# Own statistics between units of the value projection, four fc1 tiles ahead of the last transposes, closing steps in quarters, gamma loaded sooner

## What was changed

`own_stats(2)` moves from ahead of the value projection to behind its first four units (j = 0, block 2), `own_stats(3)` from j = 2 to j = 3; the sums now go to `r_rep[b]`, so that those of block 1 can be made ahead of `own_finish(0)`. Four fc1 tiles of the first half are multiplied ahead of `hid_t(7)`, in place of two. The first tile of each down stage takes banks 4 to 7 first, and the waits for `h_ev` stand behind the first tiles that don't need them. Gamma gets the place of `pt[3]` and is loaded at the start of the second down stage. For row 7 the last multiplications, squares, scalings, additions and stores are cut into four pieces of 1,024 columns in place of two of 2,048.

```diff
 def f_fc1(lc, h):
-    return lc + 2 * h if lc < 2 else 2 * lc + h
+    return lc + 4 * h if lc < 4 else 2 * lc + h
...
-    pt = [at(f"pt{s}", [128, H], F32, o * KB) for s, o in enumerate((80, 96, 64, 48))]
-    gam = at("gam", [128, H], F32, 176 * KB)
+    pt = [at(f"pt{s}", [128, H], F32, o * KB) for s, o in enumerate((80, 96, 64, 176))]
+    gam = at("gam", [128, H], F32, 48 * KB)
...
+    def pieces(i):
+        n = 4 if i == 7 else 2
+        w = H // n
+        return [(u, slice(w * u, w * u + w)) for u in range(n)]
...
         def own_stats(bi):
             t.wait_ge(st_var, bi)
             t.wait_ge(own_sum, bi - 1)
-            t.matmul(psp[:, 0], onf[:], m_rep[:], start=True, stop=True)
+            t.matmul(psp[:, 0], onf[:], r_rep[bi - 2][:], start=True, stop=True)
...
         t.wait_ge(s_onf, 16)
-        own_stats(2)
         for j in range(4):
...
-                if j == 2 and b == 2:
-                    own_stats(3)
+                if b == 2 and j in (0, 3):
+                    own_stats(2 if j == 0 else 3)
...
         t.wait_ge(ht_ev, 16)
-        fc1(0, 0)
-        fc1(1, 0)
+        for lc in range(4):
+            fc1(lc, 0)
         hid_t(7)
         t.wait_ge(ht_ev, 32)
-        fc1(0, 1)
-        fc1(1, 1)
-        for lc in range(2, 16):
+        for lc in range(4):
+            fc1(lc, 1)
+        for lc in range(4, 16):
...
-        def down_tile(n, kcs, tile_k0, is_start, is_stop, free):
+        def down_tile(n, kcs, is_start, is_stop, free, order=range(8)):
             wait_tile(n)
             w = wf[ring_slot(n)]
-            for tc in range(8):
+            for tc in order:
...
+        banks_first = (4, 5, 6, 7, 0, 1, 2, 3)
         up(0)
-        t.wait_ge(h_ev, 64)
...
-                down_tile(T_DA + 6 * fb + q, kcs, 0, q == 0, q == 5, free_a)
+                if fb == 0 and q == 2:
+                    t.wait_ge(h_ev, 64)
+                down_tile(T_DA + 6 * fb + q, kcs, q == 0, q == 5, free_a,
+                          banks_first if fb == 0 and q == 0 else range(8))
         up(1)
-        t.wait_ge(h_ev, 128)
...
-                down_tile(T_DB + 3 * fb + q, kcs, 0, q == 0, q == 2, free_b)
+                if fb == 0:
+                    t.wait_ge(h_ev, (64 + 16, 64 + 32, 64 + 44)[q])
+                down_tile(T_DB + 3 * fb + q, kcs, q == 0, q == 2, free_b,
+                          banks_first if fb == 0 and q == 0 else range(8))
+        t.wait_ge(h_ev, 128)
...
         def own_sums(b, u):
             v.wait_ge(x_ld[b], 64)
-            v.wait_ge(r_rdy, 2 + b)
             f = slice(256 * u, 256 * u + 256)
-            v.reduce_sum(m_rep[:, f], xc[b][:, :, f].rearrange("p c t -> p t c"), axis=AX.X)
+            v.reduce_sum(r_rep[b][:, f], xc[b][:, :, f].rearrange("p c t -> p t c"), axis=AX.X)
...
                 if k == 0:
+                    v.wait_ge(r_rdy, 2 + b)
                     ins = v.tensor_add(t_rep[:], sq[0][:, 0], sq[0][:, 1])
...
+        own_sums(1, 0)
         own_finish(0)
-        own_sums(1, 0)
         own_sums(1, 1)
...
-            for u in range(2):
-                f = slice(2048 * u, 2048 * u + 2048)
-                v.wait_ge(z_gam, 2 * i + u + 1)
+            for u, f in pieces(i):
+                v.wait_ge(z_gam, 2 * i + (u + 1 if i < 7 else 1 + u // 2))
...
-                    if j == 0 and b == 2 and tc == 0:
+                    if j == 1 and b == 2 and tc == 0:
                         own_sd(0)
-                    if j == 1 and b == 3 or j == 2 and b == 2:
-                        own_square(1, 8 * (j - 1) + 2 * tc)
-                        own_square(1, 8 * (j - 1) + 2 * tc + 1)
+                    if j == 2:
+                        own_square(1, 8 * (b - 2) + 2 * tc)
+                        own_square(1, 8 * (b - 2) + 2 * tc + 1)
...
-        w_half(7, 0)
-        w_half(7, 1)
+        for u in range(4):
+            w_part(7, u)
...
         y.wait_ge(f_mm, F_UB + 64)
         for tc in range(8):
             load_pa(0, tc)
+        y.dma_start(gam[:], gam_d[0:1, :].broadcast_to([128, H])).then_inc(g_ld, 16)
...
         load_pt(0)
-        y.dma_start(gam[:], gam_d[0:1, :].broadcast_to([128, H])).then_inc(g_ld, 16)
         y.dma_start(bet[:], bet_d[0:1, :].broadcast_to([128, H])).then_inc(b_ld, 16)
```

More of the change, by code:

```diff
@@ L209, in build_program @@
     sv2 = at("sv2", [128, 8, 4], F32, 117 * KB + 256)
-    zs1 = at("zs1", [128, 8, 2], F32, 117 * KB + 384)
-    zs2 = at("zs2", [128, 8, 2], F32, 117 * KB + 448)
+    zs1 = at("zs1", [128, 8, 4], F32, 117 * KB + 384)
+    zs2 = at("zs2", [128, 8, 4], F32, 117 * KB + 512)
     onf = small("onf", [128, 128])
@@ L982, in z_stats @@
         def z_stats(i):
-            v.wait_ge(z_rdy, 2 * i + 2)
-            v.reduce_sum(e(i, 7), zs1[:, i], axis=AX.X)
+            v.wait_ge(z_rdy, 2 * i + len(pieces(i)))
+            v.reduce_sum(e(i, 7), zs1[:, i, 0:len(pieces(i))], axis=AX.X)
             v.drain()
@@ L988, in z_stats @@
             v.tensor_mul(e(i, 10), e(i, 9), e(i, 9))
-            v.wait_ge(z_sq, 2 * i + 2)
-            v.reduce_sum(e(i, 8), zs2[:, i], axis=AX.X)
+            v.wait_ge(z_sq, 2 * i + len(pieces(i)))
+            v.reduce_sum(e(i, 8), zs2[:, i, 0:len(pieces(i))], axis=AX.X)
             v.drain()
@@ L1016, in dve @@
         v.wait_ge(yb_ld, 16)
-        for u in range(2):
-            f = slice(2048 * u, 2048 * u + 2048)
+        for u, f in pieces(7):
             v.wait_ge(w_rdy, 14 + u + 1)
@@ L1143, in act @@
         for h in range(2):
-            for lc in range(2):
+            for lc in range(4):
                 lat_evict(f_fc1(lc, h), lc, h)
-        for lc in range(2, 16):
+        for lc in range(4, 16):
             for h in range(2):
@@ L1176, in z_squares @@
         def z_squares(i):
-            for u in range(2):
-                f = slice(2048 * u, 2048 * u + 2048)
+            for u, f in pieces(i):
                 s.wait_ge(z_rdy, 2 * i + u + 1)
-                s.activation(junk2[u][:], pt[i % 4][:, f], AF.Square,
+                if i == 7 and u >= 2:
+                    s.wait_ge(z_sq, 2 * i + u - 1)
+                s.activation(junk2[u % 2][:, 0:f.stop - f.start], pt[i % 4][:, f], AF.Square,
                              accum_out=zs2[:, i, u:u + 1]).then_inc(z_sq, 1)
@@ L1189, in z_root, with w_part @@
             s.activation(c2[:, i, 12:13], c2[:, i, 11:12], AF.Sqrt, bias=epsc).then_inc(z_sd, 1)
-        def w_half(i, u):
-            f = slice(2048 * u, 2048 * u + 2048)
+        def w_part(i, u):
+            f = pieces(i)[u][1]
             s.wait_ge(z_c, i + 1)
@@ L1203, in act @@
             v_squares(i, (2, 3))
-            w_half(i - 1, 0)
+            w_part(i - 1, 0)
             v_root(i)
-            w_half(i - 1, 1)
+            w_part(i - 1, 1)
         z_squares(7)
         z_root(7)
-        w_half(7, 0)
-        w_half(7, 1)
+        for u in range(4):
+            w_part(7, u)
     def sp(y):
@@ L1282, in sp @@
             y.wait_ge(o_st[s], 64 if s < 3 else 32)
-        y.wait_ge(o_st7, 32)
+        y.wait_ge(o_st7, 64)
     with nc.Block() as blk:
```

## What the kernel has to compute

```python
def _layernorm(x, axis=-1, eps=1e-5):
    m = jnp.mean(x, axis=axis, keepdims=True)
    v = jnp.var(x, axis=axis, keepdims=True)
    return (x - m) / jnp.sqrt(v + eps)

def _L0_attn_ref(x, Wqkv, bqkv, Wo, bo):           # x (4, 2048, 4096), D = 1024, one head
    qkv = (jnp.einsum('bsc,cf->bsf', x, Wqkv) + bqkv).reshape(B, S, 3, d)
    q, k, v = (qkv[:, :, 0], qkv[:, :, 1], qkv[:, :, 2])
    attn = _softmax(jnp.einsum('bqd,bkd->bqk', q, k) / sqrt(d))
    return jnp.einsum('bqd,dc->bqc', jnp.einsum('bqk,bkd->bqd', attn, v), Wo) + bo

def _L0_ffn_ref(hs, gate_w, up_w, down_w, fc1_w, fc2_w, expert_w, ln_gamma, ln_beta):
    routing_weights, _ = jax.lax.top_k(hs @ gate_w, 2)
    shared_out = (jax.nn.relu(hs @ up_w) ** 2) @ down_w          # 4096 -> 8192 -> 4096
    moe_out = ((hs @ fc1_w) @ expert_w) * jnp.sum(routing_weights, -1, keepdims=True)
    return _layernorm(shared_out + moe_out @ fc2_w) * ln_gamma + ln_beta

x = x + _layernorm(_L0_attn_ref(_layernorm(x), Wqkv, bqkv, Wo, bo))
x = x + _layernorm(_L0_ffn_ref(_layernorm(x), ...))
```

## Where the time went without the edit

| | before |
|---|---|
| median of 3 runs | 3322.45 us (3322.18 to 3326.17) |
| the profiled execution: its time, its span | 3332.64 us, 3331.1 us |
| spans of cores 0 to 7 | 3320.6, 3328.9, 3322.2, 3331.0, 3331.1, 3323.0, 3301.9, 3294.9 us |
| mean granted clock of cores 0 to 7 | 0.980, 0.980, 0.979, 0.979, 0.978, 0.978, 0.988, 0.988 |
| PE busy | 3217.3 us (97%) |
| DVE, ACT busy | 630.1 us (19%), 481.7 us (14%) |
| waits of PE on L436, both | 11.1 us |
| chain that ended last | PE 85%, DMA 8%, DVE 3% |

### One profiled run, no edit

How to read it: one execution, slowest core, us unless ns; L and a number is a source line. 1 busy time by engine, 2 the same in 40 slices (tenths; PEclk the granted TensorE clock), 3 DMA queues, 4 the chain that set the end, 5 groups by cost and what they waited for, 6 DMA issues and landing times.

```text
span 3331.1 us, 37848 instructions; the slowest of 8 cores (3294.9 to 3331.1 us)
## 1 busy us (share of the span) xinstructions
PE 3217.3 (97%) x16184; PEld 1564.5 (47%) x16184; DVE 630.1 (19%) x1035; ACT 481.7 (14%) x703; POOL 137.0 (4%) x253
## 2 busy tenths in 40 slices
PE   6999999999989999999999999999999999999995
PEld 2367445854444444444444444444444444444442
DVE  3695100042730011000000000000000000011187
ACT  2122100122740000000000000000000000000066
POOL 1000000000000000000000000000000000000000
PEclk9987999999999999999999999999999999999998
DMA  9763474413692444444444555545544442899689
GB/s 162 121 112 51 74 116 77 71 32 101 225 223 46 76 76 76 76 76 76 76 76 101 102 101 101 102 101 101 101 89 89 89 89 39 184 209 203 196 232 213
DMA packets 68710, 371.82 MB, mean 112 GB/s; under 512 B 8000, under 2 KB 8384, under 8 KB 33984
## 3 DMA queue, kind: packets, MB, share of 16 engines
q0 software_dynamic: 35856, 258.03, 44.5%
q1 hardware_dynamic: 32688, 111.37, 10.4%
HBM read 545.60 MB, written 67.11 MB: 184 GB/s over the span
## 4 chain that ended last, share of the span: by engine, by line
PE 85%; DMA 8%; DVE 3%; issue 1%; DVEq 1%; ACT 1%; SPq 0%; POOL 0%; ACTq 0%; POOLq 0%
PE psp L588 36%; PE psp L664 26%; PE psp L402 8%; PE psp L411 6%; DMA out<-xs 3%; DMA pb_d<-stb 2%; PE psp L710 2%; PE psp L537 2%; PE psp L516 2%; PE psp L458 1%; DMA xc<-xb 1%; PE psp L564 1%; DMA out<-pt 1%; DMA xs<-xn 1%; DVEq L749 1%
## 5 line engine op out<-in xcount | busy, mean ns | idle before, releaser
L588 PE MATMUL psp<-hid,wf 128*128 128x512 bf16 x5120 | 1110.2, 380 | 1.2 <-DVE hid L861 1.2
L588 PEld LDWEIGHTS psp<-hid,wf 128*128 128x128 bf16 x5120 | 501.8, 98 | 607.7 <-issue 6.9
L664 PE MATMUL psp<-wf,hb 128*128 128x512 bf16 x3456 | 747.7, 379 | 4.4 <-DVE stb L937 2.8
L664 PEld LDWEIGHTS psp<-wf,hb 128*128 128x128 bf16 x3456 | 338.0, 98 | 412.9 <-issue 5.8
L928 DVE TENSOR_TENSOR hb<-rl 128x512 bf16<-128x512 bf16 x128 | 54.4, 425 | 1494.9 <-ACT rl L1157 1494.9
L664 PE MATMUL psp<-wf,moe 128*128 128x512 bf16 x1024 | 222.3, 379 | 1.6 <-DVE hb L928 1.6
L402 PE MATMUL psp<-xc,w 128*128 128x512 bf16 x896 | 204.3, 391 | 8.0 <-DVE xc L729 8.0
L1157 ACT ACTIVATE rl<-psp 128x512 bf16<-128x512 f32 x128 | 76.4, 597 | 919.2 <-PE psp L588 919.2
L664 PEld LDWEIGHTS psp<-wf,moe 128*128 128x128 bf16 x1024 | 100.1, 98 | 122.7 <-issue 2.1
L402 PEld LDWEIGHTS psp<-xc,w 128*128 128x128 bf16 x896 | 88.9, 100 | 122.9 <-issue 32.0
L710 PE MATMUL psp<-wc,hb 128*128 128x512 bf16 x640 | 139.3, 379 | 3.0 <-DVE pt L948 3.0
(11 more groups left out here) (146 smaller groups left out, 1548.5 us busy)
## 6 DMA issues: line engine op xcount, KB each, us to landing
wf<-Wup POOLq DMA_DIRECT2D x64, 1024.0 KB, 8.9
wf<-Wf POOLq DMA_DIRECT2D x32, 1024.0 KB, 9.0
wf<-WdA POOLq DMA_DIRECT2D x32, 1024.0 KB, 9.0
xc<-xb POOLq DMA_DIRECT2D x16, 1024.0 KB, 49.9
xs<-xn SPq DMA_DIRECT2D x8, 2048.0 KB, 11.0
out<-xs SPq DMA_DIRECT2D x8, 2048.0 KB, 16.3
pa_d<-sta SPq DMA_DIRECT2D x64, 256.0 KB, 6.3
wf<-WdB POOLq DMA_DIRECT2D x16, 1024.0 KB, 12.5
```

The source lines that it names most:

```text
L588: mm = t.matmul(psp[:, f % 4], w[:, 128 * c:128 * c + 128], x[:, c] if nk == 32 else x[:, c, 512 * h:512 * h + 512], start=(c == 0), stop= ...
L664: mm = t.matmul(psp[:, tc], src[:, c, 128 * tc:128 * tc + 128], w[:, 512 * k:512 * k + 512], start=(is_start and k == 0), stop=(is_stop an ...
```

## Expected

The prediction took TensorE to bound the kernel; gains of 11 (statistics), 4 (fc1 tiles), 3 (`hb`), 3 (the end) and 1 us (gamma) made 22 us, so 3300 us, range 3262 to 3309.

## Measured

Change in run time: -0.42%.

The whole change takes 3307.75 us (median of 6 runs, 3304.56 to 3310.48), beside 3322.31 us for the kernel before (6 runs, 3316.46 to 3326.17): the ratio is 0.9958, 95% interval 0.9947 to 0.9969, so 14.6 us (0.44%) faster. The profiled execution took 3304.56 us, its slowest core 3303.0 us.

The account below looks back on a forecast made before the run.

Parts of the forecast that it names:

- idle time of TensorE taken away shortens the chain nearly one for one: Rule for nearly every place the change touches, as TensorE stands idle there for another engine.
- The statistics: Float32 statistics matmuls: both waits for VectorE's running sum should go, 11.1 us in two places.
- The 0.81 clock: Low clock in the value projection, some 30 us on cores 0 to 5; near 3268 us without it, chance one in three.
- the likeliest case: Over the whole kernel: the low clock from the value projection stays, and the time is 3300 us.
- Four fc1 tiles: Ahead of the last transposes: two more fc1 groups cover the 6.0 us wait for ScalarE's rows, counted as 4 us.
- The waits on `hb`: Two waits, 3.3 us, go as routed tiles and early hidden tiles come first; counted as 3 us.
- gamma: Its earlier load frees VectorE in the closing stage, where TensorE hardly waits: 1 us.
- The quarters: At the end: half the last 1.91 us square exposed, 2.29 us wait halved, last store halved; about 3 us together.
- the last store: At the kernel's end: the store is half as long, part of the roughly 3 us for the end.
- the sum of 22 us: Whole kernel: 11 + 4 + 3 + 3 + 1 = 22 us gained, so 3300 us.

## Afterwards

### Why the prediction was right about faster, and where its sum was off

The main cause of the measured 14.6 us is the move of the statistics. With that part alone in the kernel before, the time fell by 17.3 us (3303.98 beside 3321.24 us, ratio 0.9949, 0.9930 to 0.9968); with every other part but that one it did not fall at all (ratio 1.0005, 0.9983 to 1.0028). The prediction started from the rule that idle time of TensorE taken away shortens the chain nearly one for one. That held for the statistics. For the other parts it did not: their waits went as forecast, and others of the same size came in their place.

- **The statistics were to bring 11 us, their two waits.** They brought about 15: on cores at full clock the scores began at 655.5 us before and at 640.4 us after. The waits were counted rightly (11.1 us on most cores, up to 12.5). Left out was what follows an idle stretch. On the slowest core of before the granted clock is 0.50 in the later part of each wait and while the statistics matmuls behind it run, so these run at 1.2 GHz: those of the sums took 1.06 to 1.19 us each, and take 0.59 us at 2.4 GHz after the change. A group of four took 3.42 and 3.55 us up to the next matmul, and takes 1.72 us now. That is 3.5 us for the two groups, and with 11.1 us of waits it makes 14.6 of the 15 us. The Trainium skill, "TensorE: Matmul & The Clock Gate", Part 1, says that a clock gate runs an idle TensorE at half its clock and that activity releases it. The trace agrees: the mean from 190 to 200 us was 0.66 with the wait and is 1.00 without it.
- **The 0.81 clock was given one chance in three to go, with 3268 us, and the likeliest case kept it.** It went: in all six runs of the change every core had a mean of 0.985 or more. But the time was 3307.75 us, since the timed runs of before, to judge by their times, had hardly any of it to lose. The low clock was read from one profiled execution (3332.64 us, six cores at 0.81) and taken as part of the 3322.45 us of the timed runs, which is near the time without it: on a chip where it was rare the kernel before took 3321.24 us, and where all runs had it 3336.45 us. That the change takes it away is shown there: 12 of 12 runs of before had it, 0 of 4 after, and the gain was 35.1 us (ratio 0.9895, 0.9879 to 0.9910). With the first statistics pair left in place and only the second moved, 10 of 10 runs had it again, and a gain could not be told from none (ratio 0.9999, 0.9975 to 1.0022). Its size was put at some 30 us (from 3300 us that gives 3270, not 3268); it is about 25 us on a core (scores at 680 in place of 655 us).
- **Four fc1 tiles were to bring 4 us; they brought none.** The last transposes no longer wait for ScalarE's rows, but the tiles come later than TensorE now wants them: 1.1 to 8.0 us of waits per core. From the scores to the gate it is 374.6 us before and 375.0 us after, and 374.1 us with two tiles put back alone. I saw the full DMA engines and still counted two thirds of the wait as gain; the tiles' landing times should have been read.
- **The waits on `hb` were to bring 3 us and gamma 1 us.** The waits on `hb` went (3.3 us per core), but the stretch from the gate matmuls to the closing stage got 12.9 us longer, not shorter. TensorE waits 12.6 us per core on average there for sums with the parked partial products, where it waited 0.4 us. Each core also has a window of 20 us between 2850 and 2910 us with a mean clock of 0.76 to 0.91, where before all were at 1.00, so here too a wait costs more than itself. One cause is shown, and it is the smaller part: gamma was priced by what it frees in the closing stage alone, and not by what its 2 MB push aside where it is put. There the stage already moves weight tiles of up to 1,024 KB next to the parked sums' loads and stores, and the DMA engines are busy 0.97 of the time from 2810 to 2870 us. Gamma took 57.4 us to land in place of 16.1, and the slowest store of a sum 32 to 38 us in place of 21 to 25. With gamma alone put back, the stretch took 4.6 us less and the closing stage 4.3 us more: a swap, and its 3303.21 us can't be told from the whole change. Its waits for the sums were still 7.9 us. "DMA: Bandwidth & Descriptors" of the Trainium skill says, under "Issuing engines are not separate DMA queues", that DMAs started by different engines run on the same 16 DMA engines and interleave. Here gamma and the stores are both issued by SyncE, so the runs do not separate that sharing from one load standing ahead of the stores in SyncE's own queue.
- **The quarters were to bring 3 us.** The compute part came, at 1.2 us: from row 7's last layer norm, its multiplication by gamma, to the end of the last addition it is 19.95 us before and 18.73 us after on core 0. The last square takes 1.06 us, not 1.91, and the addition waits 1.45 us, not 2.29. The step that failed is the last store, which was to take half as long because it is half as large: the slowest of the last stores took 8.6 us to land as a mean over the cores before (halves, 6.1 to 10.6) and 10.3 us after (quarters, 7.8 to 12.6). From the last matmul to the end it is 39.2 us before and 39.8 us after in the two first profiles. With the quarters in place and gamma late it took 39.7 us, against 39.6 us on the same chip with neither. On two other chips it was 2.6 and 2.8 us less with quarters and early gamma than in the kernels without them; what made that is not separated.

So the sum of 22 us was 14.6 us in fact: 4 us more from the statistics, and everything else, 11 us expected, close to nothing. That the forecast of 3300 us came within 8 us of 3307.75 is in part luck, as the statistics brought more and the rest less. The low clock was taken as part of the time before and as staying; neither was so, and the two errors cancel.

What stays open is why waits for the sums come in the second down stage even without early gamma: 4.5 us per core on average with the statistics alone moved, 5.7 with one of their pairs alone, 7.9 with the whole change and gamma late, against 0.4 and 1.9 in the two profiles of before. The 12.9 us above are measured against a profile in which six cores had the 0.81 clock and two not. In runs of before without the 0.81 stretch the cores end near 3310 us, but a full-clock core beside cores that have it ends near 3302 to 3304 us, so by an estimate from these ends some 6 to 8 of the 12.9 us would be there in the timed runs of before as well. That would fit cores that contend for memory when they run in step, but chips differ too, and no run separates the two. The other parts have a share all the same: with all of them but the statistics, gate to closing was 10.7 us longer than before on the same chip, with two cores at 0.81. Whether the 0.81 stretch needs the idle time itself, or just the place of the float32 matmuls ahead of the value projection, wasn't tried either.

### What to carry to other kernels

Read a TensorE wait together with the granted clock in the windows behind it: here an idle time of 6 us cost the wait, 1.8 us for four matmuls at half the clock and, on some chips, 160 us at 0.81. Before you move a load to hide it, look at the DMA share where it goes: in this stage, with the engines busy 0.97 of the time, it wasn't hidden but paid by the stores issued behind it. And look at the granted clock of every core in several runs before you take one profile for the kernel's usual state.

### What was not expected of the hardware

- The 0.81 clock came on pairs of cores (0 and 1, 2 and 3, 4 and 5, 6 and 7), not on whole dies: in one run cores 4 and 5 had 0.980 on average and 6 and 7 on the same die 0.989 and 0.988. The Trainium skill, "TensorE: Matmul & The Clock Gate", Part 1, tells of a peak-current limiter that takes a whole die to 13/16 of its clock once three of its cores multiply densely. The level agrees (0.81); the reach does not, and all eight cores also ran the same dense matmuls at 1.00. The measurement decides here.
- Once there, it lasted some 160 us, from 203 to 205 us until 364 to 367 us on each core that had it in three traces, through a second idle time too (the clock read 0.50 there, then 0.81 again), and did not return in the value projection of the core's own blocks or in any later stage.
- Chips differ: on one, 1 of 8 runs of the kernel before had the stretch (median 3321.24 us), on two others all of 21 and all of 12 (3336.7 and 3336.45 us).
